# Macaron block on one core: the router's logits summed by TensorE and read by ScalarE, with reordered seams

## The chip, the cores and the metric

One core of a Trainium2 chip runs the whole program in one launch. The metric is the device time of one execution in microseconds, lower is better; of several executions the median is given.

## What is computed

A block of three parts on x of 1024 tokens by 256 channels: half a feed-forward layer, an attention layer, half a feed-forward layer, each on a layer-normalised x.

```python
x = x + 0.5 * ffn(layernorm(x))
x = x + attention(layernorm(x))
x = x + 0.5 * ffn(layernorm(x))

def ffn(x):                       # 8 experts of 176, top 2, and a shared one
    s = sqrt(softplus(x @ gate_w.T))
    _, idx = top_k(s + gate_b, 2)
    cw = sum_k one_hot(idx_k) * s[idx_k]
    y = sum_e (cw[:, e] * silu(x @ w1[e].T) * (x @ w3[e].T)) @ w2[e].T
    return y + (silu(x @ sw1.T) * (x @ sw3.T)) @ sw2.T

def attention(x):                 # 16 heads of 128, causal, linear position bias
    q, k = rmsnorm(x @ Wq), rmsnorm(x @ Wk)
    y = softmax(q @ k.T / sqrt(128) + bias) @ (x @ Wv)
    return rmsnorm(y) @ Wproj
```

## The kernel before

Tokens lie in eight blocks of 128 rows. Each operand of a product is kept as a high part, rounded to the fast 32-bit form, and a low part, the rest. ScalarE writes the high part of a PSUM bank to SBUF (`stream_hi`, `x_hi`, `pt_hi`, `values_hi`), and VectorE or GpSimd subtracts to get the low part (`stream_lo`, `x_lo`, `pt_lo`, `v_lo`). A product is then the sum of two or three cheap matmuls.

Every engine has one program in a hand-written order, and they meet at semaphores. A wait in an engine's program holds all that stands behind it.

**Stages.** A stream m (0 to 5) is one half of x, normalised, transposed by TensorE (`transpose_stream`), and split: 0 and 1 for the first feed-forward layer, 2 and 3 for attention, 4 and 5 for the second. `ffn(f)` runs twice. In it the router goes first: `logits(half)` multiplies the gate's weights `gw2` by the stream, where columns 0 to 7 of `gw2` are the gate's high part and 8 to 15 its low part, so the result has two sets of eight rows. ScalarE copies half 0 of it to `lgT` (`copy_logits`), VectorE half 1 (L890). `logits_by_token` transposes `lgT` to tokens by 16, and VectorE adds the two sets (L898, L899) to `z`. A chain of small steps on VectorE, with Abs, Exp, Ln, Ln, Exp of ScalarE between them (L616), gives the scores and the combine weights, which go through DRAM to be spread over partitions. ScalarE loads another table before it and after it. Meanwhile TensorE makes products a and b (`up`, L1206) of the first units; three banks of each are there, and the next one waits for ScalarE's silu (L603) and VectorE's gate (L869). VectorE's gate of unit 0 in the second layer (`gated(1, 0)`) stands ahead of its router steps. `back` (L1238) is the down product; `add_half` adds half of it to x.

**Weights.** `up_a` is cast by ScalarE in two parts (L678, L680) with `copy_logits(0)` between them; `up` waits for both.

**Into head 0.** `project_qkv(0, tb)` (L1182) makes q, k, v of a block; blocks 0 to 3 are made inside `ffn(0)`, blocks 4 to 7 after stream 3. ScalarE copies each to `qkv` (`qkv_row`, L593). GpSimd squares q and k of a half (`square_qk`, L485), VectorE sums (`qk_sum`, L814), ScalarE takes the reciprocal root (`qk_rsqrt`), GpSimd scales (`scale_qk`, L491), TensorE transposes (`transpose_half`, L1341), ScalarE and VectorE split (L698, L1011). GpSimd's `v_lo` of head 0 (L537) stands between squares and scaling of half 1. `body(i)` handles row blocks t = 0 to 7 of head i: `score(i, par, t + 2)` (L1282), `bias_and_min` (VectorE, L995: adds the bias, takes the minimum, writes `neg_max`), `exp` (L687), `transpose_p` (L1290), `pt_hi`, `pt_lo` (L1006), `values`, and it projects head i + 1 meanwhile. Score t needs `bias_and_min` of t - 1. In head 0 the second half of q and k is transposed at t = 1, behind both projections of that step.

**Into the second layer.** After head 15, `stay_busy(count, bank)` (L1153) puts products of the identity between real work; each makes two records. VectorE does low part 0 of stream 4, normalises half 1, then does low part 1. Two output transfers of 512 KB end the program.

## Time and profile before

| | us |
|---|---|
| median of 3 executions | 701.22 (699.3 to 702.67) |
| the profiled execution | 699.54 |
| its span, first to last instruction | 697.7 |
| mean granted TensorE clock | 0.998 |

| engine | busy us | share of the span |
|---|---|---|
| TensorE (PE) | 666.0 | 95% |
| VectorE (DVE) | 510.3 | 73% |
| ScalarE (ACT) | 464.1 | 67% |
| GpSimd (POOL) | 307.0 | 44% |

The program has four parts: the first feed-forward layer to about 99 us, the passage into head 0 to about 123 us, the heads to about 602 us, the second layer to the end. A row of the timeline gives a start, a duration, the engine and line, the operation with what it writes and reads, how many were merged, and in brackets how long the engine stood idle before it and what ended that. An idle time matters only where it is on the chain that reaches the end; starts and ends of the same chain on the four engines have to be laid beside each other. Ends of matmuls are modelled, so the distance between starts is the safer measure of one.

### The profile page before, as it was taken

What the parts mean: (1) busy time and instruction counts of PE and PEld (TensorE: products, weight loads), DVE (VectorE), ACT (ScalarE), POOL (GpSimd) and SP (SyncE); (2) the same over time, 40 slices, a digit from 0 to 9 for tenths busy, and PEclk for the clock granted to TensorE, in tenths of its full rate; (3) what the DMA queues carried; (4) which work ended last, traced back from release to release, by engine and by line L of the source; (5) the groups of instructions that cost most, each with busy time, mean ns of one, the idle gap of its engine ahead of it and who ended that gap; (6) DMA issues with size and microseconds to landing.
All of it is one profiled execution on the core that took longest, in us unless ns stands there. A gap on an engine that the chain in (4) does not pass through costs nothing.

```text
span 697.7 us, 13813 instructions
## 1 busy us (share of the span) xinstructions
PE 666.0 (95%) x4550; PEld 623.2 (89%) x4550; DVE 510.3 (73%) x1207; ACT 464.1 (67%) x1024; POOL 307.0 (44%) x193
## 2 busy tenths in 40 slices
PE   3999997899999999999999999999999998979997
PEld 2788887899999999999999999999999997958886
DVE  5756654668796877878687787868778788766654
ACT  6455756778677777868777786867778676554442
POOL 4176625535354353545345444534544430204662
PEclk9999999999999999999999999999999999999999
DMA  6292000001000000000000010000000001007500
GB/s 202 95 241 81 1 1 24 0 24 31 9 24 8 24 8 23 30 8 23 8 23 8 23 30 8 23 8 23 8 0 8 8 1 48 1 1 186 149 30 31
DMA packets 18321, 25.81 MB, mean 37 GB/s; under 512 B 2704, under 2 KB 10096, under 8 KB 18288
## 3 DMA queue, kind: packets, MB, share of 16 engines
q1 hardware_dynamic: 18288, 25.38, 12.9%
q8 instruction: 19, 0.31, 0.2%
q14 instruction: 14, 0.11, 0.1%
HBM read 24.26 MB, written 1.11 MB: 36 GB/s over the span
## 4 chain that ended last, share of the span: by engine, by line
PE 81%; DVE 8%; ACT 5%; issue 3%; POOL 2%; DMA 1%; DVEq 0%; SPq 0%; POOLq 0%; ACTq 0%
PE ps L1182 19%; PE ps L1315 14%; PE ps L1282 13%; PE ps L1206 9%; PE ps L1290 8%; PE ps L1365 6%; PE ps L1238 5%; PE ps L1341 4%; POOL ff_h L500 1%; DVE pT_lo L945 1%; DVE pT_lo L1006 1%; ACT srow L687 1%; PE ps L1192 1%; DMA qT_hi<-cw_dram 1%; ACT kT L629 1%
## 5 line engine op out<-in xcount | busy, mean ns | idle before, releaser
L1006 DVE TENSOR_TENSOR pT_lo<-ps,pT_hi 128x512 fp32r<-128x512 f32 (+1 forms) x192 | 101.7, 552 | 68.3 <-ACT pT_hi L694 68.3
L485 POOL TENSOR_TENSOR sq<-qkv 128x1024 f32<-128x1024 f32 x32 | 60.6, 1894 | 149.1 <-ACT qkv L593 149.1
L593 ACT ACTIVATE qkv<-ps 128x384 f32<-128x384 f32 x128 | 62.5, 488 | 87.5 <-PE ps L1182 85.2
L1282 PE MATMUL ps<-kT,qT_hi 128*128 128x512 f32 (+3 forms) x384 | 108.8, 364 | 6.6 <-DVE neg_max L995 3.4
L687 ACT ACTIVATE srow<-srow,neg_max 128x128 f32<-128x128 f32 (+7 forms) x128 | 99.2, 775 | 21.6 <-DVE neg_max L995 20.9
L995 DVE CUSTOM_DVE_ANT_0 srow<-ps,alibi 128x128 f32<-128x128 f32 (+7 forms) x128 | 96.3, 753 | 6.3 <-issue 6.3
L491 POOL TENSOR_TENSOR qkv<-qkv,qk_r 128x1024 f32<-128x1024 f32 x32 | 60.7, 1898 | 77.1 <-ACT qk_r L708 77.1
L694 ACT ACTIVATE pT_hi<-ps 128x512 fp32r<-128x512 f32 (+1 forms) x192 | 86.1, 483 | 8.1 <-PE ps L1290 7.5
L1315 PE MATMUL ps<-pT_lo,v_hi 128*128 128x256 f32 x320 | 90.0, 281 | 0.0
L1315 PE MATMUL ps<-pT_hi,v_hi 128*128 128x256 f32 x320 | 89.9, 281 | 0.0
L1315 PE MATMUL ps<-pT_hi,v_lo 128*128 128x256 f32 x320 | 89.9, 281 | 0.0
L1290 PE MATMUL ps<-ident,srow 128*128 128x128 f32 x576 | 85.6, 276 | 1.1 <-ACT srow L687 0.7
L1182 PE MATMUL ps<-w_hi,xT_hi 128*128 128x384 f32 x240 | 82.4, 344 | 0.8 <-DVE xT_lo L855 0.8
L1182 PE MATMUL ps<-w_lo,xT_hi 128*128 128x384 f32 x240 | 80.8, 337 | 0.0
L1182 PE MATMUL ps<-w_hi,xT_lo 128*128 128x384 f32 x240 | 80.8, 337 | 0.0
L1282 PEld LDWEIGHTS ps<-kT,qT_hi 128*128 128x128 f32 x384 | 63.0, 191 | 12.9 <-DVE neg_max L995 4.3
L1290 PEld LDWEIGHTS ps<-ident,srow 128*128 128x128 f32 x576 | 67.1, 142 | 3.4 <-ACT srow L687 0.9
L1282 PE MATMUL ps<-kT,qT_lo 128*128 128x128 f32 (+2 forms) x192 | 65.7, 342 | 0.0
L869 DVE TENSOR_TENSOR srow<-ps,ff_s 128x512 f32<-128x512 f32 x52 | 35.5, 690 | 40.7 <-ACT ff_s L603 28.5
L1315 PEld LDWEIGHTS ps<-pT_lo,v_hi 128*128 128x128 f32 x320 | 61.0, 191 | 0.0
L1315 PEld LDWEIGHTS ps<-pT_hi,v_hi 128*128 128x128 f32 x320 | 61.0, 191 | 0.0
L1315 PEld LDWEIGHTS ps<-pT_hi,v_lo 128*128 128x128 f32 x320 | 60.9, 190 | 0.0
(179 smaller groups left out, 1719.6 us busy)
## 6 DMA issues: line engine op xcount, KB each, us to landing
raw<-w_qkv SPq DMA_DIRECT2D x16, 384.0 KB, 3.0
raw<-w_proj SPq DMA_DIRECT2D x16, 128.0 KB, 2.1
qT_hi<-cw_dram SPq DMA_DIRECT2D x8, 256.0 KB, 6.6
qT_lo<-cw_dram SPq DMA_DIRECT2D x8, 224.0 KB, 5.2
raw<-w_down SPq DMA_DIRECT2D x2, 768.0 KB, 6.6
x<-x_in SPq DMA_DIRECT2D x2, 512.0 KB, 4.1
qT_lo<-cw_dram SPq DMA_DIRECT2D x8, 128.0 KB, 5.3
qT_lo<-cw_dram SPq DMA_DIRECT2D x4, 256.0 KB, 5.4
```

The lines of the kernel that those rows point to most:

```text
L485: pool.tensor_tensor(sq[:, :, :], qk, qk, ALU.mult).then_inc(s_sq, 1)
L491: pool.tensor_tensor(qk, qk, r, ALU.mult).then_inc(s_qkn, 1)
L593: act.activation(qkv[:, tb, :], ps[:, M_BANK + tb % 2, 0:3 * D], ACT.Copy).then_inc(s_row, 1)
L687: act.activation(row, row, ACT.Exp, bias=neg_max[:, par, t:t + 1], scale=-1.0, accum_out=row_sum[:, par, t:t + 1]).then_inc(s_exp, 1)
L694: act.activation(pair_part(pT_hi, t, b0, nb), chunk_bank(t, c, nb), ACT.Copy).then_inc(s_pthi, 1)
L995: dve.tensor_tensor_reduce(out=srow[:, P * ROW_AT[t]:P * ROW_AT[t] + k], in0=scores[:, score_at(t):score_at(t) + k], in1=alibi[:, par, T - ...
L1006: dve.tensor_tensor(pair_part(pT_lo, t, b0, nb), chunk_bank(t, c, nb), pair_part(pT_hi, t, b0, nb).bitcast(F32), ALU.subtract).then_inc(s_ ...
L1182: last = pe.matmul(ps[:, M_BANK + tb % 2, 0:3 * D], a[:, c, tb * P:(tb + 1) * P], b[:, c, :], start=m == 0, stop=m == last_of)
L1206: last = pe.matmul(ps[:, bank, :], weights[:, c, jt * P:(jt + 1) * P], part[:, c, half * HT:(half + 1) * HT], start=n == 0, stop=n == 3)
L1282: last = pe.matmul(out_, a[:, par, q], b[:, par, k], start=n == 0, stop=n == 2)
L1290: last = pe.transpose(ps[:, PT_BANK + (FIRST[t] + c) % 2, b * P:(b + 1) * P], srow[:, (ROW_AT[t] + b0 + b) * P:(ROW_AT[t] + b0 + b + 1) * ...
L1315: last = pe.matmul(out_, a[:, par, s, :], b[:, PAIR_AT[u] + s, first:], start=s == 0 and m == 0, stop=s == blocks - 1 and m == 2, skip_gro ...
```

## The change

- The router's two sets are summed by TensorE: the transposes of `logits_by_token` become products with `add_parts`, two 8 by 8 identities stacked, made once in `prepare_small`. ScalarE reads the sums from the bank with Abs, and copies them to `z` after Exp. VectorE's two steps go. (The chain's counts become 19 and 6.)
- `logits` goes through the high parts first, then the low parts, with a wait for each part. The first projection after stream 3 does the same.
- At the start ScalarE normalises one block, forms the factors of half 1, then the other three; VectorE prepares the gate's weights before it normalises.
- Into head 0: the values are split in two halves; VectorE squares and sums q and k of blocks 4 to 7 one by one (`first_row_squares`), in place of GpSimd's squares and one sum; VectorE takes `bias_and_min` of t = 2 ahead of the first `pt_lo`; the transposes of the second half, and ScalarE's part of them, go ahead of the projections of t = 1.
- Into the second layer: 5 `stay_busy` products in place of 10, both low parts of stream 4 ahead of normalising, product a ahead of the transposes of stream 5, product b ahead of the second logits.
- The output of the second half goes in two transfers, each after its own add.

Left out of the diff are counts of semaphores that follow from this, and views that are defined earlier.

```diff
@@ -175 +175 @@
+        add_parts = sb("add_parts", [2 * E, E])
@@ -431 +437 @@
             spread_weights(1)
-            for half in range(2):
-                sp.wait_ge(s_acc, 2 * 3 + 2 * half)
-                sp.dma_start(out[half * HT:(half + 1) * HT, :].rearrange("(b p) c -> p b c", p=P),
-                             x[:, half * HB:(half + 1) * HB, :]).then_inc(s_out, 16)
-            sp.wait_ge(s_out, 32)
+            for added, first, end in ((2, 0, HB), (3, HB, HB + 2), (4, HB + 2, TB)):
+                sp.wait_ge(s_acc, 4 + added)
+                sp.dma_start(out[first * P:end * P, :].rearrange("(b p) c -> p b c", p=P), x[:, first:end, :])\
+                    .then_inc(s_out, 16)
+            sp.wait_ge(s_out, 48)
@@ -532 +538 @@
             split_w(1, 1)
-            square_qk(0, 1)
-            pool.wait_ge(s_vhi, 1)
-            pool.tensor_tensor(v_lo[:, 0, :, :], qkv[:, :, 2 * D:3 * D], v_hi[:, 0, :, :].bitcast(F32), ALU.subtract)\
-                .then_inc(s_vlo, 1)
+            for half in range(2):
+                pool.wait_ge(s_vhi, half + 1)
+                blocks = half_blocks(half)
+                last = pool.tensor_tensor(v_lo[:, 0, blocks, :], qkv[:, blocks, 2 * D:3 * D],
+                                          v_hi[:, 0, blocks, :].bitcast(F32), ALU.subtract)
+            last.then_inc(s_vlo, 1)
             scale_qk(0, 1)
@@ -607 +615 @@
                     act.preload_act_table_set("natural_log_exp_and_others")
-                for n, (name, src, func, scale, after_dve) in enumerate((
-                        ("a", "z", ACT.Abs, 1.0, 2), ("u", "a", ACT.Exp, -1.0, 2), ("lw", "w", ACT.Ln, 1.0, 3),
-                        ("L", "sp", ACT.Ln, 1.0, 12), ("s", "L", ACT.Exp, 0.5, 14))):
+                act.wait_ge(s_logit, f + 1)
+                logits = ps[:, G_BANK, 0:TB * E]
+                act.activation(R["a"][:, :], logits, ACT.Abs).then_inc(s_rt_act, 1)
+                act.wait_ge(s_rt_act, RT_ACT * f + 1)
+                act.activation(R["u"][:, :], R["a"][:, :], ACT.Exp, scale=-1.0).then_inc(s_rt_act, 1)
+                act.activation(R["z"][:, :], logits, ACT.Copy).then_inc(s_rt_act, 1)
+                for name, src, func, scale, after_dve in (
+                        ("lw", "w", ACT.Ln, 1.0, 1), ("L", "sp", ACT.Ln, 1.0, 10), ("s", "L", ACT.Exp, 0.5, 12)):
                     act.wait_ge(s_rt_dve, base + after_dve)
-                    if n == 1:
-                        act.wait_ge(s_rt_act, RT_ACT * f + 1)
                     act.activation(R[name][:, :], R[src][:, :], func, scale=scale).then_inc(s_rt_act, 1)
@@ -670 +681 @@
             row_shifts(0)
-            normalise(0)
+            normalise(0, (0,))
             norm_factors(1)
+            normalise(0, range(1, HB))
             stream_hi(0)
@@ -736 +748 @@
+            def first_values_hi(half):
+                act.wait_ge(s_row, HB * (half + 1))
+                blocks = half_blocks(half)
+                act.activation(v_hi[:, 0, blocks, :], qkv[:, blocks, 2 * D:3 * D], ACT.Copy).then_inc(s_vhi, 1)
+
             def body(i, it, par):
@@ -745 +762 @@
                         y_hi(i - 1, 1)
+                    if t == half_steps(i)[0] == half_steps(i)[1]:
+                        second_half(i, par, 0)
+                        second_half(i, par, 1)
                     if nxt and t < HB:
@@ -784 +801 @@
             stream_hi(3)
+            first_values_hi(0)
             exp(0, 0, 0)
...
                     exp(0, 0, 1)
-            values_hi(0, 0)
+            first_values_hi(1)
             qk_rsqrt(0, 1)
@@ -821 +839 @@
                 dve.tensor_tensor(gw2[:, :, E:2 * E], gw[:, :, :], gw2[:, :, 0:E].bitcast(F32), ALU.subtract)\
+                    .then_inc(s_gw, 1)
+                dve.tensor_tensor(add_parts[:, :], ident[0:2 * E, 0:E], ident[0:2 * E, E:2 * E], ALU.add)\
                     .then_inc(s_gw, 1)
@@ -892 +912 @@
                 r = {name: tile[:, :] for name, tile in R.items()}
-                logits = ps[:, G_BANK, 0:TB * 2 * E].rearrange("p (b e) -> p b e", b=TB)
-                by_block = R["v"][:, :].rearrange("p (b e) -> p b e", b=TB)
-                dve.wait_ge(s_logit, f + 1)
-                step(dve.tensor_copy(by_block, logits[:, :, E:2 * E]))
-                step(dve.tensor_tensor(R["z"][:, :].rearrange("p (b e) -> p b e", b=TB), logits[:, :, 0:E],
-                                       by_block, ALU.add))
                 after_act(2)
...
                 step(dve.reciprocal(r["rd"], r["d"]))
-                after_act(3)
+                after_act(4)
                 step(dve.tensor_tensor(r["lw"], r["lw"], r["i"], ALU.add))
@@ -912 +926 @@
                 step(dve.tensor_scalar(r["mn"], r["z"], LN_FLOOR * float(np.log(2.0)), 0.0, ALU.add, ALU.min))
-                after_act(4)
+                after_act(5)
                 step(dve.tensor_tensor(r["L"], r["L"], r["mn"], ALU.add))
-                after_act(5)
+                after_act(6)
                 step(dve.tensor_tensor(r["b"], r["s"], gb[:, :], ALU.add))
...
@@ -972 +981 @@
                 norm_stats(m)
+            prepare_small()
             normalise(1)
-            prepare_small()
             stream_lo(0)
@@ -995 +1004 @@
                                          accum_out=neg_max[:, par, t:t + 1]).then_inc(s_ttr, 1)
+
+            def first_row_squares(tb):
+
+                dve.wait_ge(s_row, tb + 1)
+                for a in range(2):
+                    at = 2 * (tb - HB) + a
+                    part = qkv[:, tb, a * D:(a + 1) * D]
+                    last = dve.tensor_tensor_reduce(out=sq[:, tb - HB, a * D:(a + 1) * D], in0=part, in1=part, scale=1.0,
+                                                    scalar=0.0, op0=ALU.mult, op1=ALU.add,
+                                                    accum_out=qk_ss[:, 1, at:at + 1])
+                if tb == TB - 1:
+                    last.then_inc(s_qkss, 1)
@@ -1070 +1091 @@
+            def leading(i, t):
+                return isinstance(i, int) and (i, t) == (0, 0)
+
             def body(i, it, par):
...
                         bias_and_min(n, 1 - par, 1)
+                    if leading(i, t):
+                        bias_and_min(i, par, t + 2)
                     if att and t < 7:
@@ -1087 +1113 @@
                         y_lo(i, 0)
-                    if att and t < TB - 2:
+                    if att and t < TB - 2 and not leading(i, t):
                         bias_and_min(i, par, t + 2)
@@ -1121 +1147 @@
                 .then_inc(s_regroup, 1)
-            qk_sum(0, 1)
+            for tb in range(HB, TB):
+                first_row_squares(tb)
             run_heads(dve, body)
@@ -1134 +1161 @@
             norm_stats(5)
-            stream_lo(4, (0,))
+            stream_lo(4)
             normalise(5)
-            stream_lo(4, (1,))
             stream_lo(5)
@@ -1163 +1189 @@
                     pe.wait_ge(s_wlo, n + 1)
-                if isinstance(n, int) and n == 0 and tb % HB == 0:
-                    pe.wait_ge(s_xTlo, CC * (3 + tb // HB))
+                first = isinstance(n, int) and n == 0 and tb == HB
+                if isinstance(n, int) and n == 0 and tb == 0:
+                    pe.wait_ge(s_xTlo, CC * 3)
                 if isinstance(n, int) and n == 0 and HB <= tb < HB + 2:
@@ -1176 +1203 @@
                 whi, wlo = weights_of(n)
-                m = 0
-                for c in range(CC):
-                    for a, b in ((xT_hi, whi), (xT_hi, wlo), (xT_lo, whi)):
-                        last = pe.matmul(ps[:, M_BANK + tb % 2, 0:3 * D], a[:, c, tb * P:(tb + 1) * P], b[:, c, :],
-                                         start=m == 0, stop=m == last_of)
-                        m += 1
+                terms = [(c, a, b) for c in range(CC) for a, b in ((xT_hi, whi), (xT_hi, wlo), (xT_lo, whi))]
+                if first:
+                    terms = [term for part in (xT_hi, xT_lo) for term in terms if term[1] is part]
+                for m, (c, a, b) in enumerate(terms):
+                    if first:
+                        pe.wait_ge(s_xThi if a is xT_hi else s_xTlo, CC * 3 + c + 1)
+                    last = pe.matmul(ps[:, M_BANK + tb % 2, 0:3 * D], a[:, c, tb * P:(tb + 1) * P], b[:, c, :],
+                                     start=m == 0, stop=m == last_of)
                 last.then_inc(s_qkv, 1)
...
                 def logits(half):
-                    pe.wait_ge(s_gw, 2)
-                    pe.wait_ge(s_xTlo, CC * (4 * f + half + 1))
-                    for n, (c, part) in enumerate((c, part) for c in range(CC) for part in (xT_hi, xT_lo)):
-                        last = pe.matmul(ps[:, G_BANK + half, :], gw2[:, c, :], part[:, c, half_columns(half)],
-                                         start=n == 0, stop=n == 3)
+                    pe.wait_ge(s_gw, 3)
+                    for part, ready in ((xT_hi, s_xThi), (xT_lo, s_xTlo)):
+                        for c in range(CC):
+                            pe.wait_ge(ready, CC * (4 * f + half) + c + 1)
+                            last = pe.matmul(ps[:, G_BANK + half, :], gw2[:, c, :], part[:, c, half_columns(half)],
+                                             start=part is xT_hi and c == 0, stop=part is xT_lo and c == CC - 1)
                     last.then_inc(s_lgT, 1)
...
                             pe.wait_ge((s_lg0, s_lg1)[tb // HB], f + 1)
-                        last = pe.transpose(ps[:, G_BANK, tb * 2 * E:(tb + 1) * 2 * E], lgT[:, tb * P:(tb + 1) * P],
-                                            ident[0:2 * E, 0:2 * E])
+                        last = pe.matmul(ps[:, G_BANK, tb * E:(tb + 1) * E], lgT[:, tb * P:(tb + 1) * P],
+                                         add_parts[:, :], start=True, stop=True)
                     last.then_inc(s_logit, 1)
@@ -1244 +1274 @@
                 if f == 1:
+                    product(A_BANKS[0], up_a, units[0][2], 0).then_inc(s_a, 1)
                     transpose_stream(5)
-                    product(A_BANKS[0], up_a, units[0][2], 0).then_inc(s_a, 1)
+                    product(B_BANKS[0], up_b, units[0][2], 0).then_inc(s_b, 1)
                 logits(1)
-                if f == 1:
-                    product(B_BANKS[0], up_b, units[0][2], 0).then_inc(s_b, 1)
                 logits_by_token()
@@ -1398 +1431 @@
                         project_qkv(n, 2 * t + 1)
-                    if t == half_steps(i)[0] == half_steps(i)[1]:
-                        for which in (0, 1):
-                            transpose_half(1 if which == 0 else xuse(i, QB) - 1, half_bank(i, which), s_qkn, 2 * i + 2,
-                                           qk_blocks(1, 1 - which))
                     if prev and t == 3:
@@ -1432 +1461 @@
             transpose_stream(4)
-            stay_busy(10, 2)
+            stay_busy(5, 2)
             ffn(1)
...
```

## Rows read from the trace of the kernel before

**Rows 1.** Busy time by stretch: length, PE, PEld, DVE, ACT, POOL, clock, DMA.
```profile
122.00:600.00 478.00, 472.62 (x3418) 456.07 (x3419) 378.72 (x942) 350.51 (x812) 212.07 (x120) 1.00 0.05 16
610.00:615.00 5.00, 3.57 (x25) 3.05 (x24) 2.52 (x7) 2.88 (x6) 0.00 (x0) 1.00 0.00 0
615.00:620.00 5.00, 4.22 (x23) 3.04 (x22) 2.73 (x6) 2.47 (x5) 0.00 (x0) 1.00 0.01 3
620.00:625.00 5.00, 4.63 (x20) 3.38 (x18) 3.88 (x15) 1.97 (x5) 0.00 (x0) 1.00 0.00 2
```

**Rows 2.** Timeline of start and first router, all engines: start, length, idle before.
```profile
7.74 2.07 ACT L578 ACTIVATE ysq<-x,shift,rstd 128x256 f32<-128x256 f32 x4
...
10.27 1.38 DVE L847 TENSOR_SCALAR srow<-x,mv,rstd 128x256 f32<-128x256 f32 x4 [2.09 <-ACT rstd L564]
...
12.87 1.16 ACT L586 ACTIVATE xT_hi<-ps 128x512 fp32r<-128x512 f32 x2 [0.33 <-PE ps L1159]
13.10 2.47 DVE L855 TENSOR_TENSOR xT_lo<-ps,xT_hi 128x512 fp32r<-128x512 f32 x4
...
16.22 1.51 ACT L680 ACTIVATE up_a<-srow 128x1584 fp32r<-128x1584 bf16 x1
...
18.62 0.26 ACT L616 ACTIVATE r_a<-r_z 128x64 f32<-128x64 f32 x1 [0.90 <-DVE r_z L899]
...
24.98 0.50 PE L1206 MATMUL ps<-xT_hi,up_a 128*128 128x512 f32 x1 [1.12 <-ACT ff_s L603]
```

**Rows 3.** Timeline of TensorE from stream 3 to score 4 of head 0.
```profile
107.00 0.46 PE L1182 MATMUL ps<-w_hi,xT_hi 128*128 128x384 f32 x1 [0.80 <-DVE xT_lo L855]
...
117.22 0.73 PE L1282 MATMUL ps<-kT,qT_hi 128*128 128x512 f32 x2 [2.39 <-DVE neg_max L995]
...
122.93 0.62 PE L1282 MATMUL ps<-kT,qT_hi 128*128 128x384 f32 x2 [1.46 <-DVE qT_lo L1011]
```

**Rows 4.** Timeline of the other engines in the same stretch, engine by engine.
```profile
105.02 1.09 ACT L586 ACTIVATE xT_hi<-ps 128x512 fp32r<-128x512 f32 x2 [0.28 <-PE ps L1159]
...
106.87 0.28 DVE L995 CUSTOM_DVE_ANT_0 srow<-ps,alibi 128x128 f32<-128x128 f32 x1
...
107.08 0.08 DVE L995 DVE_READ_ACCUMULATOR2_ANT neg_max<- 128x1 f32 x1
...
114.39 1.22 DVE L814 TENSOR_REDUCE qk_ss<-sq 128x8 f32<-128x1024 f32 x1 [4.66 <-POOL sq L485]
...
112.46 1.90 POOL L485 TENSOR_TENSOR sq<-qkv 128x1024 f32<-128x1024 f32 x1 [5.83 <-ACT qkv L593]
114.31 2.35 POOL L537 TENSOR_TENSOR v_lo<-qkv,v_hi 128x1024 fp32r<-128x1024 f32 x1
116.62 1.90 POOL L491 TENSOR_TENSOR qkv<-qkv,qk_r 128x1024 f32<-128x1024 f32 x1
```

**Rows 5.** Timeline from head 15 to the dense part of the second layer, by engine.
```profile
608.59 2.40 PE L1153 MATMUL ps<-ident 128*128 128x128 f32 x20
612.42 0.47 PE L1192 MATMUL ps<-xT_hi,gw 128*128 128x512 f32 x1 [1.43 <-DVE xT_lo L855]
...
616.15 0.47 PE L1192 MATMUL ps<-xT_hi,gw 128*128 128x512 f32 x1 [0.78 <-DVE xT_lo L855]
...
618.19 0.66 PE L1200 MATMUL ps<-ident,qkv 16*128 16x16 f32 x8
...
625.83 0.50 PE L1206 MATMUL ps<-xT_hi,up_a 128*128 128x512 f32 x1 [1.20 <-ACT ff_s L603]
...
619.48 0.26 ACT L616 ACTIVATE r_a<-r_z 128x64 f32<-128x64 f32 x1 [2.17 <-DVE r_z L899]
...
610.29 1.38 DVE L847 TENSOR_SCALAR srow<-x,mv,rstd 128x256 f32<-128x256 f32 x4
```

**Rows 6.** DMA issues: what, count, KB each, median us from issue to landing.
```profile
raw<-w_proj SPq DMA_DIRECT2D x16, 128.0 KB, 2.1
...
out<-x SPq DMA_DIRECT2D x1, 512.0 KB, 2.9
```

27 lines of the change are left out of this document (14 added, 13 removed).

## The prediction

> **What bounds the kernel now.** I read the stretches by stage first, then the matmul engine's own gaps, then what released each gap. In the sixteen heads (122 to 600 us) TensorE is busy for 472.6 of 478 us [rows 1], and nothing in the change touches the loop over heads. So a gain can only come from the seams: the start up to the first dense matmuls, the passage from the first feed-forward stage to head 0, the passage from head 15 to the second feed-forward stage, and the output. In each seam the question is which wait ends last. TensorE's gaps there are: 1.12 us before 24.98 [rows 2]; 0.80, 2.39 and 1.46 us before 107.00, 117.22 and 122.93 [rows 3]; 1.43, 0.78 and 1.20 us before 612.42, 616.15 and 625.83 [rows 5]. After 24.98, 122.93 and 628.8 TensorE is nearly gapless, so a shift of those points is a shift of everything behind them.
>
> **Start and first router.** The path runs: statistics, normalise, transposes, high part of the transposed stream (ScalarE), low part (VectorE), logits, router chain, table load, silu, TensorE's fourth unit at 24.98. Four parts of the change lie on it.
> - ScalarE normalises one block, then forms the second half's factors, then three blocks. Four blocks took 2.07 us, so some 0.52 each [rows 2]. The factors (about 0.5 us with their waits) end near 8.8 instead of 10.2, and VectorE's normalise of half 1 (was 10.27 to 11.65) ends near 10.2. The first transposes start some 0.5 us later (10.4, was 9.96), but the second group no longer waits for VectorE; the last of them moves by about +0.25, and so the last high part ends at 14.3 (was 14.03).
> - VectorE's small preparation goes ahead of the normalise, into time in which it waited for the factors. Before, the low parts could only start at 13.10, though the first high part was there at 11.7; four of them took 2.47 to 15.57. Now each follows its high part, the last at 14.3 to 14.95: 0.6 us earlier. With the high-part matmuls first, one matmul of 0.4 us instead of four follows it, 0.7 us less. VectorE's copy of the logits (0.68) thus starts near 15.5, not 16.9.
> - TensorE sums the two sets: eight products with an 8-column moving side in place of eight transposes. The trace has no such product. The eight transposes took 0.66 us together [rows 5]; if the product goes through in two records each, as the other full-precision products of this kernel do, the added eight records cost from nothing (hidden in the pipeline) to 0.26 us each, the modelled length of one 128-column record, whose pitch is 0.12 (twenty in 2.40 us) [rows 5]. I take the pitch of the transposes, 0.07 to 0.12, and since half of the blocks run while VectorE still copies, +0.3 us on the path, between 0 and 1.
> - Two VectorE steps (0.23 each, with the hand-over some 0.5 us) leave, ScalarE reads the bank itself (Abs), and its copy of z falls between Exp and Ln, while VectorE forms w and the Ln waits for that anyway: nothing on the path; 0.26 us if that cover is gone.
>
> The logits would be ready near 17.1, but ScalarE, in its own order, still has the second up_a cast (1.51, was to 17.73 [rows 2]). The first cast follows the last high part, which is 0.25 later, the copy of logits follows at once, and the second cast ends near 17.6. Abs starts there instead of 18.62: **1.0 us**. The rest of the chain is unchanged and TensorE had 1.12 us of slack in its gap, so all of it arrives at 24.98. From there to 97 us TensorE is dense.
>
> **First feed-forward stage to head 0.** Times here are those of the kernel before, so that only this stage's own gain shows.
> - TensorE's first projection of the second half waited for both low parts (gap to 107.00, six matmuls to 108.34 [rows 3]). The four high-part matmuls now go at 106.0 to 106.8, on high parts that end at 105.6 and 106.1 [rows 4], and only two follow the last low part: done near 107.4, 0.9 us earlier, and with it the rows of the second half (last row 111.5, was 112.4).
> - The chain behind the last row is what made the two big gaps: GpSimd squares (112.46, 1.90), VectorE sums (114.39, 1.22), rsqrt, GpSimd's v_lo (2.35, in front of the scaling), scaling at 116.62 to 118.5, with the score-2 bias of VectorE queued behind the sum until 116.6 [rows 4]. The new one: VectorE squares and sums each block as it arrives. A 128x128 step of this custom form takes 0.28 and its accumulator read about 0.08 [rows 4]; a block has two, 0.6 to 0.7 us, and only the last block's lie behind the last row: 112.2. Rsqrt ends at 112.75. v_lo goes in halves (1.2 each), the second at 112.15 to 113.35, scaling 113.4 to 115.3: 3.2 us earlier. VectorE is free for score 2's bias at 112.2 (was 116.6), and it takes that ahead of the first pT_lo.
> - TensorE: scores 2 to 111.6, two projections of head 1 to 113.6, scores 3 to 114.7 without the 2.39 gap. Now the moved transposes stand in front of two projections and wait for the scaling, 0.7 us; queued behind them are projections of head 1, which the rows, squares and scaling of head 1 wait for. Transposes to 116.4, projections to 118.5, and meanwhile ScalarE and VectorE split q and k (until 118.05). Scores 4 start at 118.85 instead of 122.93, and the 1.46 gap is gone: **4.1 us** for the stage. If the squares cost double and v_lo's half takes its full 2.35, the scaling comes 1.8 us later, and the gain is 2.3; if score 4 is held by nothing else, it can't exceed the 4.65 us of the three gaps. Late next is the bias of score 4, some 0.3 us, which TensorE has other work for.
>
> **Head 15 to the second feed-forward stage.** VectorE does both low parts before it normalises half 1 (610.29 was its start [rows 5]; now 610.9), so the first logits end at 611.35, not 613.5; product a follows, the transposes of half 1 start at 612.35 (was 613.42), the high parts end at 614.0, the low parts at 614.8 (was 616.0), and with product b ahead of the second logits and high parts first, the last logit matmul ends at 615.25, not 617.3: 2.1 us. The copy ends at 615.95. The products of half 0 run during it. VectorE's gate of unit 0 (0.69) stood between the copy and its two logit steps; ScalarE now reads the bank while that runs. The logits are ready at 616.7, ScalarE's table load ends at 615.9, Abs starts at 616.75 instead of 619.48, and VectorE's w at 617.4 instead of 620.19: **2.8 us**. TensorE has three units to do (5.9 us from 616.7, to 622.6) and then waits for the silu that shifts by 2.8 too: 623.0 for 625.83. If the summing products cost 1 us, 2.1.
> Five products fewer keep TensorE busy (1.2 of 2.40 us [rows 5]); they are in its gap and cost nothing.
>
> **Output.** The last 512 KB landed 2.9 us after their issue, 128 KB pieces elsewhere in 2.1 [rows 6]. With 256 KB sent one VectorE add (0.65 us) earlier, the last piece takes between: **0.6 us**, bounds 0 and 0.8. Its extra issue lies before the last add ends.
>
> **Sum.** 1.0 + 4.1 + 2.8 + 0.6 = 8.5 us. Against the profiled execution, 699.54 (span 697.7): 691.0. The median of the three runs, 701.22, lies 1.7 above it; carried over, 692.7.
>
> **The rivals.**
> - The chain into head 0 holds: the moved transposes wait in front of the projections, for squares, v_lo or scaling that come as late as before (118.5). Then TensorE stands until 118.5, and score 4 starts near 122: this stage gives 0.9, not 4.1, and the time is 695.9. For it: four engines must hand over in time, and a new wait stands at the head of TensorE's queue. Against: the rows of the old chain add up to 3 us that are simply no longer in it. Chance 0.16.
> - The router gains little: two-record products at 0.26 us each (2 us for half the blocks and more for all), or a slow read of the bank by ScalarE, take back 1.0 at the start and 2.0 at the end: 695.7. Against it: pitch of all small products in the trace. Chance 0.11. The change not doing what it says belongs here.
> - Slower: fewer keep-busy products ahead of the second feed-forward stage, and TensorE's granted clock falls from 2.4 to 1.2 GHz when it stands. Until 625 TensorE is busy for 3.57 + 4.22 + 4.63 = 12.4 us [rows 1], which would double: 692.7 + 12.4 = 705.1; it decides from 8.5 us of work at the lower level. Against: the profile grants 1.00 in all these stretches, although TensorE stood for 1.43 us there and for 2.39 us at 117 [rows 3, 5], and the new order leaves it shorter gaps than before. The Trainium skill (TensorE: Matmul & The Clock Gate, Part 1) has the clock follow recent activity, and its Part 4 says that transposes don't count as activity in the same way; by that rule a fall is possible here, and the rows so far show none. Chance 0.05.
> - The gains add to more: gaps in head 1 and before the ends shrink as well, 690. Chance 0.05.
> - Seams that close give the time back in a wait of head 0 or 1 that I don't see, under 3.5 us of gain: about 699. Chance 0.08.
>
> **How the numbers follow.** Forecast 692.7, chance 0.55. The low end takes the larger bounds (4.65, 0.8) and half the distance between profile and median: 689.5. The high end covers either of the first two rivals with the small bounds: 697.2. What can be told from no change is 0.5%, 3.5 us. Faster: 0.55 + 0.16 + 0.11 + 0.05 = 0.87; same 0.08; slower 0.05.
>
> **What would show it.** Abs of the first router near 17.6 and TensorE's fourth unit at 24.0; scores 4 of head 0 five us earlier than 122.93 (1.0 + 4.1) with one gap of some 0.7 before the moved transposes; the span from scores 4 to head 15 unchanged; Abs to last logit matmul of the second router 1.5 us, not 2.2; the granted clock 1.00 until the output; 2.3 us from last issue to landing. Wrong would be: squares over 0.4 us each, a scaling after 116, a summing product over 0.15 at pitch, or a new gap in head 1.

## The result, and the profile after

The changed kernel takes 693.16 us (median of 4, 692.52 to 693.27) against 701.06 (median of 4 on the same chip, 699.3 to 702.67): a ratio of 0.987, 95% interval 0.984 to 0.991. The forecast was 692.7. The profiled execution takes 693.12 (span 691.2), where the sum of the prediction gave 691.0 from 699.54. So the two profiles differ by 6.4 us and not by 8.5, and the two medians by 7.9: a miss of 2.1 us in the seams, and one of 1.7 us in what was carried to the median, on the other side. The rest of this document is about these two.

The first view is again the busy time by stretch, here of the kernel after; its columns are those of [rows 1].

```profile
25.00:104.00 79.00, 77.72 (x463) 68.20 (x463) 50.98 (x83) 43.69 (x80) 40.52 (x27) 1.00 0.29 80
104.00:123.00 19.00, 17.70 (x113) 16.42 (x112) 12.18 (x46) 13.42 (x33) 8.17 (x5) 1.00 0.07 22
123.00:590.00 467.00, 463.23 (x3350) 446.92 (x3348) 371.28 (x926) 346.37 (x803) 210.53 (x118) 1.00 0.05 16
```

The same three stretches of the kernel before, with the same bounds, had 78.49, 13.84 and 463.23 us of TensorE. The passage into head 0 is filled, the heads are untouched, and the stretch from 25 to 104 us, which the prediction called dense, is 0.8 us emptier than it was.

The timeline of start and first router, to be laid beside [rows 2]:

```profile
8.11 0.14 DVE L837 CAST gw<-gw 128x16 fp32r<-128x16 f32 x1
...
8.46 0.11 DVE L841 TENSOR_TENSOR gw<-gw 128x16 fp32r<-128x16 f32 x1
...
8.81 1.38 DVE L867 TENSOR_SCALAR srow<-x,mv,rstd 128x256 f32<-128x256 f32 x4 [0.18 <-ACT rstd L572]
...
14.07 0.60 ACT L594 ACTIVATE xT_hi<-ps 128x512 fp32r<-128x512 f32 x1 [0.26 <-PE ps L1185]
...
15.98 0.57 ACT L605 ACTIVATE qkv<-ps 16x512 f32<-16x512 f32 x1
16.46 1.50 ACT L692 ACTIVATE up_a<-srow 128x1584 fp32r<-128x1584 bf16 x1
18.59 0.22 ACT L620 ACTIVATE r_a<-ps 128x64 f32<-128x64 f32 x1 [0.62 <-PE ps L1230]
...
16.10 0.68 DVE L910 COPY qkv<-ps 16x512 f32<-16x512 f32 x1 [0.70 <-PE ps L1222]
...
16.60 1.95 PE L1230 MATMUL ps<-add_parts,qkv 16*128 16x8 f32 x16 [0.54 <-ACT qkv L605]
```

VectorE's small steps and its normalise come near where the prediction put them (the normalise ends at 10.19). But the last high part ends at 14.67, not 14.3, and the second `up_a` cast, which was to be the bound, at 17.96. ScalarE then waits another 0.62 us, for TensorE: the sixteen records of the summing products take 1.95 us at a steady pitch of 0.12, where eight transposes took 0.66 [rows 5]. Nor are half of them hidden, as the prediction had it: ScalarE's copy of half 0 stands behind its first `up_a` cast and ends at 16.55, VectorE's copy of half 1 ends at 16.78, so nearly all sixteen run behind both copies. Abs is where it was, 18.59 for 18.62, and the fourth unit starts at 24.77 for 24.98.

Between there and 104 us, the timeline of SP's queue and TensorE's only new gap:

```profile
29.24 0.51 SPq L403 DMA_DIRECT2D cw_dram<-cw_row  x1
...
32.05 2.67 SPq L411 DMA_DIRECT2D qT_hi<-cw_dram  x6
...
39.16 0.39 PE L1268 MATMUL ps<-pT_hi,kT 128*128 128x256 f32 x1 [0.92 <-DVE pT_lo L954]
```

The combine weights' write is issued 0.21 us earlier than before (29.24 for 29.45), but the first transfer that reads them back, which waits for that write to land, is issued 2.81 us behind it, where before it was 1.83 (31.28). What hangs on it, GpSimd's weighing and TensorE's down product, is then late: transposes of stream 3 start at 104.74, 0.41 us later than before.

The passage, TensorE and then VectorE and GpSimd, answering to [rows 3] and [rows 4]:

```profile
115.85 1.09 PE L1370 MATMUL ps<-ident,qkv 128*128 128x128 f32 x8 [0.81 <-POOL qkv L497]
...
119.12 0.60 PE L1311 MATMUL ps<-kT,qT_hi 128*128 128x384 f32 x2
...
112.16 0.29 DVE L1014 CUSTOM_DVE_ANT_0 sq<-qkv 128x128 f32<-128x128 f32 x1
112.37 0.08 DVE L1014 DVE_READ_ACCUMULATOR2_ANT qk_ss<- 128x1 f32 x1
112.38 0.55 DVE L1004 CUSTOM_DVE_ANT_0 srow<-ps,alibi 128x384 f32<-128x384 f32 x1
...
112.65 1.29 POOL L544 TENSOR_TENSOR v_lo<-qkv,v_hi 128x512 fp32r<-128x512 f32 x1 [4.25 <-ACT v_hi L754]
113.90 1.90 POOL L497 TENSOR_TENSOR qkv<-qkv,qk_r 128x1024 f32<-128x1024 f32 x1
```

The sum of squares is ready 0.1 us behind the last square, the scaling starts at 113.90 (forecast 113.4, on a start of the stage that lay 0.41 earlier), and the three gaps of [rows 3] have become one of 0.81. Scores 4 start at 119.12, 3.81 earlier; measured from stream 3, which is 0.41 late, the stage gives 4.2. The transposes behind head 15 start at 590.88 for 594.78, 3.90 earlier: nothing of it is given back in 470 us of heads.

The second router, against [rows 5]:

```profile
611.40 1.95 PE L1230 MATMUL ps<-add_parts,qkv 16*128 16x8 f32 x16
...
619.57 0.50 PE L1236 MATMUL ps<-xT_hi,up_a 128*128 128x512 f32 x1 [0.42 <-ACT ff_s L611]
...
613.39 0.22 ACT L620 ACTIVATE r_a<-ps 128x64 f32<-128x64 f32 x1 [1.50 <-PE ps L1230]
...
613.93 0.20 DVE L916 TENSOR_SCALAR r_w<-r_u 128x64 f32<-128x64 f32 x1 [1.15 <-ACT r_u L622]
```

Here too ScalarE waits for the products (1.50 us, of it 1.2 behind the copy of the logits, which ends at 612.19). w is at 613.93 for 620.19, 6.26 earlier, so this seam gives 2.36. The last adds start at 686.79 for 693.07, and the span ends 6.5 earlier, so the output gives 0.2. The terms of the two profiles, in order of time, are then 0.2 (start), -0.6 (25 to 104 us), 4.2 (passage), 0.1 (heads), 2.4 (second router) and 0.2 (output): 6.5.

### The profile page after: what moved, and what is told of

Read it like the earlier page. It is cut to its first block, busy times and chain, and to the rows that moved or that the text cites. A ratio compares the mean times of both kernels' runs of the same rounds, so it can differ in the third digit from the quotient of the medians.

```text
span 691.2 us, 13830 instructions
## 1 busy us (share of the span) xinstructions
PE 667.0 (97%) x4556; PEld 624.9 (90%) x4556; DVE 510.7 (74%) x1219; ACT 464.4 (67%) x1027; POOL 305.0 (44%) x193
## 3 DMA queue, kind: packets, MB, share of 16 engines
HBM read 24.26 MB, written 1.11 MB: 37 GB/s over the span
## 4 chain that ended last, share of the span: by engine, by line
PE 85%; DVE 6%; ACT 4%; issue 2%; DMA 1%; POOL 0%; DVEq 0%; SPq 0%; ACTq 0%; POOLq 0%
PE ps L1212 19%; PE ps L1344 14%; PE ps L1311 14%; PE ps L1236 11%; PE ps L1319 8%; PE ps L1268 7%; PE ps L1394 6%; PE ps L1370 4%; DVE pT_lo L1027 1%; PE ps L1185 1%; ACT srow L699 1%; DVE bn L851 1%; DVE x L1090 1%; DMA qT_hi<-cw_dram 1%; PE ps L1230 1%
## 5 line engine op out<-in xcount | busy, mean ns | idle before, releaser
L491 POOL TENSOR_TENSOR sq<-qkv 128x1024 f32<-128x1024 f32 x31 | 58.7, 1894 | 144.6 <-ACT qkv L601 144.6
```

What stands on the lines that cost most here:

```text
L491: pool.tensor_tensor(sq[:, :, :], qk, qk, ALU.mult).then_inc(s_sq, 1)
```

## The experiments

Where not said otherwise each kernel is the changed one with one edit, and a time is a median. Medians of the kernel before were 703.12 (23 executions), 702.19 (23), 701.89 (7) and 702.15 (11) in the four groups in which the kernels ran; each ratio is against its own group. The changed kernel was repeated in the first group alone, so a difference to it is between two chips for the second group (one record each, the held cast, the start alone, the squares on GpSimd) and the fourth (the last kernel); the third ran on the chip of the first.

**The changed kernel again**, to see what varies.

> The changed kernel, unchanged, for a second profile beside the next runs. The first profile had a TensorE gap of 0.92 us at 39.16 and the spread transfers issued 2.81 us after the write of the combine weights (1.83 in the kernel before). Theory A, the landing of that write varies from run to run: the distance of the two issues differs again, and the gap with it. Theory B, the change causes it (the weights are written 0.2 us earlier and meet other transfers): the distance stays at 2.8 and the gap at 0.9. Time 693 by both, give or take 0.5.

Measured 693.3 (692.23 to 693.68, 6 executions), ratio 0.986 (0.982 to 0.990). In this profile the write and the first read are issued 2.26 us apart (30.02 and 32.28), and the gap in front of the down product is 0.41. So the 2.81 was this execution's landing. Laid beside the profiles of all kernels below that change the changed kernel: with 1.82 us between the two issues the gap is 0.46 to 0.53 in four and none in one, and with 2.81 to 2.97 it is 0.92 to 1.11. (1.96 and 2.26 go with 0.25 and 0.41, but in these two profiles TensorE was also slowed before, see the last section.) A late landing thus costs some 0.5 us. Another 0.5 stands in profiles with an early landing too, where the kernel before has no gap. The traces show where it comes from. The gap waits for VectorE's low part of the first weighed product, which reads two operands from SBUF. Here it is with GpSimd's step beside it, first in the kernel before, then in the headline profile of the changed kernel:

```profile
37.54 0.68 DVE L945 TENSOR_TENSOR pT_lo<-ysqT,kT 128x512 fp32r<-128x512 f32 x1
37.57 1.80 POOL L500 TENSOR_TENSOR ff_h<-qT_hi,srow 128x512 f32<-128x512 f32 x1 [0.77 <-issue]
...
38.06 1.05 DVE L954 TENSOR_TENSOR pT_lo<-ysqT,kT 128x512 fp32r<-128x512 f32 x1
...
37.27 1.28 POOL L506 TENSOR_TENSOR ff_h<-qT_hi,srow 128x512 f32<-128x512 f32 x1
```

In the first pair VectorE starts 0.03 us ahead and takes 0.68; GpSimd's weighing of the next product takes 1.80, for the usual 1.30. In the second GpSimd is ahead, and VectorE takes 1.05. In the kernel with the late transposes (below) GpSimd is ahead by 0.05 us (36.70 and 36.75), and VectorE takes 1.80. Over all fourteen profiles the low part takes 0.68 in three, and these have no gap; in the other eleven GpSimd's weighing starts ahead of it, it takes 1.05 to 1.80 and ends some 0.55 us behind GpSimd's end, and ten of them have the gap. So this half is a collision of VectorE and GpSimd, and less than 0.1 us can decide which is held. This is read from the traces; no run moves it on purpose.

**The router's two sets by transposes and VectorE's steps**, as before, at both routers.

```diff
-  pe.matmul(ps[:, G_BANK, tb * E:(tb + 1) * E], lgT[:, tb * P:(tb + 1) * P], add_parts[:, :], start=True, stop=True)
+  pe.transpose(ps[:, G_BANK, tb * 2 * E:(tb + 1) * 2 * E], lgT[:, tb * P:(tb + 1) * P], ident[0:2 * E, 0:2 * E])
```

> The changed kernel with the router's old steps: transposes of both sets, two VectorE steps, Abs from z. Theory A, the eight products cost sixteen records at 0.12 us and give back what the two steps saved: this kernel reaches VectorE's first chain step 0.4 us earlier in the first layer (ScalarE's second weight cast, ending at 17.96, is what Abs waits for) and 0.2 later in the second, so it is within 0.5 us of the changed one, rather faster: 692.8. Theory B, of the forecast, the sum on TensorE is worth 0.3 us in the first and 0.7 in the second layer: 694.1.

Measured 692.5 (691.91 to 692.79, 6), ratio 0.985 (0.981 to 0.989), 0.8 us under the changed kernel of the same group. Its timeline:

```profile
16.41 0.66 PE L1233 MATMUL ps<-ident,qkv 16*128 16x16 f32 x8 [0.66 <-ACT qkv L605]
...
16.26 1.51 ACT L689 ACTIVATE up_a<-srow 128x1584 fp32r<-128x1584 bf16 x1
17.68 0.24 ACT L624 ACTIVATE r_a<-r_z 128x64 f32<-128x64 f32 x1
```

Now Abs follows the cast at once, at 17.68, as the prediction had it (17.6), and the unit is at 24.00 (forecast 24.0), 0.77 earlier than in the changed kernel's profile and 0.57 earlier than in that of the kernel with late transposes (24.57), whose logits came at the same time. So the bound named there was right for this kernel, and it is the headline edit that puts itself behind it. In the second layer both forms come out alike: from the transposes behind head 15 to w it is 23.03 us here and 23.05 in the changed kernel. There the added products cost what VectorE's two steps and its gate in front of them cost.

**The products in one record each**: `lgT` and `add_parts` in the fast 32-bit form, which drops low bits of the logits.

```diff
-  add_parts = sb("add_parts", [2 * E, E])
+  add_parts = sb("add_parts", [2 * E, E], F32R)
-  lgT = flat[0:2 * E, T:2 * T]
+  lgT = qT_lo[0:2 * E, 0, :]
```

> The changed kernel with the transposed logits and the stacked identities rounded to the fast 32-bit form (logits lose low bits), so that each summing product is one record. Theory A, the two records of the full-precision product are what ate the router's gain: eight records end 1.0 us earlier, the first layer gains 0.6 of it (ScalarE's weight cast is next, at 18.0), the second 1.0: 691.7. Theory B, the small products cost by count of instructions or by weight load, whatever their form: 693.2.

Measured 691.44 (690.93 to 692.29, 4), ratio 0.985 (0.982 to 0.987).

```profile
16.84 0.60 PE L1230 MATMUL ps<-add_parts,qT_lo 16*128 16x8 f32 x4
...
17.68 0.60 PE L1230 MATMUL ps<-add_parts,qT_lo 16*128 16x8 f32 x4 [0.24 <-DVE qT_lo L910]
```

Eight records, still some 0.12 apart (the first of a group starts the row, the last ends 0.60 later). Halving their number moves Abs from 18.59 to 18.32, although VectorE's copy came 0.85 us later in this profile (it ends at 17.63 for 16.78): from its end to Abs it is 0.69 us for 1.81. The second Abs, against head 15, moves by some 0.5 us. So it is the count of records at this pitch that costs, and no single slow one.

**The router's change alone, on the kernel before.**

> The kernel before with only the router's new steps (products with two stacked identities, read by ScalarE, two VectorE steps fewer). Theory A: nothing in the first layer (sixteen records end at 18.8, Abs starts there, 18.6 before, but a step is saved behind it), 0.4 us lost in the second, where all sixteen follow product b: 701.4 where the kernel before has 701.0. Theory B: 1.0 us gained in all, 700.0.

Measured 706.45 (702.73 to 710.0, 12), ratio 1.005 (1.002 to 1.008): the headline edit by itself is a loss of 0.5%, 3.3 us by the medians, and more than its products explain. VectorE and GpSimd in its timeline:

```profile
10.31 2.62 DVE L853 TENSOR_SCALAR srow<-x,mv,rstd 128x256 f32<-128x256 f32 x4 [2.09 <-ACT rstd L565]
12.85 1.47 DVE L823 CAST gw<-gw 128x16 fp32r<-128x16 f32 x1
...
14.54 2.69 DVE L827 TENSOR_TENSOR gw<-gw 128x16 fp32r<-128x16 f32 x1
...
11.28 3.02 POOL L463 CAST up_b<-alibi 128x1584 fp32r<-128x1584 bf16 x2 [8.48 <-DMA alibi<-w_up_b]
```

The same stretch of the kernel before:

```profile
11.95 1.22 DVE L823 TENSOR_TENSOR gw<-gw 128x16 fp32r<-128x16 f32 x1
...
11.64 2.95 POOL L462 CAST up_b<-alibi 128x1584 fp32r<-128x1584 bf16 x2 [8.84 <-DMA alibi<-w_up_b]
```

Steps that take 1.38, 0.14 and 0.11 us in the changed kernel take 2.62, 1.47 and 2.69 beside GpSimd's casts, and each ends within 0.15 us of the end of the GpSimd instruction beside it (12.78, 14.29 and 17.20). In these two profiles the amount caught goes with the landing of `w_up_b`: GpSimd started at 11.28 here, and at 11.64 in the kernel before, whose only long step was L823, 1.22 us. The low parts start 4.1 us later than before (17.23 for 13.10), and the combine weights are written 6.3 us later (35.74 for 29.45), nearly all of this profile's 6.4. The 2.2 us between are TensorE's: behind a wait of 3.69 us its logit matmuls start 0.43 us apart and not 0.23, the summing products come on top, and behind them the granted clock falls to 0.50. Why this kernel is caught more often than the kernel before isn't shown; `add_parts` is one more VectorE step in the row (17.15, 0.15 us). VectorE's low parts of the streams, which read one operand from PSUM, keep their 0.69 beside the same cast in the changed kernel. This agrees with the Trainium skill (SBUF — State Buffer, Who interferes with whom), by which a VectorE instruction with two SBUF inputs, or a cast or tensor_scalar in its two-port mode, blocks against a GpSimd instruction that reads SBUF.

**Is that overlap what spreads the kernel before?** Two kernels, each the kernel before with one edit. In the first GpSimd's cast waits for VectorE's preparation:

```diff
+  pool.wait_ge(s_gw, 2)
   pool.wait_ge(s_in_b, 16)
```

> The kernel before with one wait added: GpSimd's casts of up_b and of the down weights wait until VectorE has prepared the gate's weights, so the two don't run at the same time. Nothing else moves. Theory A: the spread goes, 700 us in all executions, although a wait was added. Theory B: as the kernel before, 703, or slower by what the casts come later.

In the second only the start is as changed (ScalarE's normalise split, VectorE's preparation ahead of its normalise):

> The kernel before with only the start part (one block normalised ahead of the factors of half 1, VectorE's preparation ahead of its normalise). Seen so far: the kernel before spreads from 698.7 to 707.9 us, the changed one from 692.2 to 693.7, and in a profile of a slow execution VectorE's SBUF-to-SBUF steps at 12.85 and 14.54 took 1.47 and 2.69 us for 128x16 elements while GpSimd's cast ran. Theory A, that overlap makes the spread, and the part moves those steps ahead of the cast: all executions within 1.5 us, median 699.0. Theory B, the spread comes from elsewhere (DRAM, clock): median and spread as before, less 0.5: 702.

The first measured 700.55 (698.72 to 701.44, 12), ratio 0.997 (0.995 to 0.999), the second 701.18 (699.8 to 702.88, 12), ratio 0.999 (0.997 to 1.000). Of the 23 executions of the kernel before in that group (700.65 to 706.29) nine were above 703; of these two kernels' 24 none. Five of the nine also have a mean granted clock of 0.990 or 0.991, where the two kernels' 24 have 0.995 to 0.999. VectorE's three steps in the first, and the cast behind them:

```profile
11.66 0.17 DVE L820 CAST gw<-gw 128x16 fp32r<-128x16 f32 x1
...
12.04 0.11 DVE L824 TENSOR_TENSOR gw<-gw 128x16 fp32r<-128x16 f32 x1
...
12.22 2.96 POOL L463 CAST up_b<-alibi 128x1584 fp32r<-128x1584 bf16 x2 [9.42 <-DVE gw L824]
```

An added wait made the kernel faster, by 0.3%. That the long tail comes from this overlap is shown as far as it vanishes with it in both ways; how much of it is VectorE's stall and how much a clock that falls behind it isn't, since no profile of a tail execution of the kernel before itself was taken. What stays is as telling: with the cast held the median is still 1.8 us above the profiled execution (698.72), which is the only one of twelve at a granted clock of 0.999; the other eleven have 0.996 to 0.998 and take 700.12 to 701.44. The start part has no other gain that its median shows: its profile has the unit at 25.10, no earlier than before's 24.98. That profile also shows what a lower clock costs in the passage into head 0:

```profile
118.00:120.00 2.00, 2.00 (x8) 1.91 (x8) 1.04 (x4) 0.84 (x4) 0.81 (x1) 0.62 0.02 4
```

Behind the gap of 2.39 us the clock is at 0.62 and then at 0.53 until 122, and from scores 3 to scores 4 it is 7.27 us (117.50 to 124.77) for the 5.71 of the kernel before.

**The passage into head 0 as before**, all of it.

> The changed kernel with the whole passage into head 0 as before (GpSimd squares and one sum, v_lo whole, transposes of the second half behind both projections of t = 1, score 2's bias behind the first low part, first projection in the old order). Theory A: the passage gives 4.3 us in the profile and nothing gives it back, so this kernel is 4.3 slower than the changed one: 697.3. Theory B, the passage's gain is partly made by what stands around it (a later start leaves the same waits): under 3 us, 696.

Measured 697.17 (696.46 to 698.85, 10), ratio 0.992 (0.989 to 0.995): 3.9 over the changed kernel of its group, against 4.1 forecast for the stage. The gaps of 0.80, 2.39 and 1.46 us are back, to the hundredth [rows 3]. Its two halves apart:

```diff
-  for tb in range(HB, TB): first_row_squares(tb)      # VectorE
+  qk_sum(0, 1)
+  square_qk(0, 1)                                     # GpSimd, ahead of v_lo
```

> The changed kernel with the squares and sums of blocks 4 to 7 back on GpSimd and in one VectorE sum; halves of v_lo, early bias and early transposes stay. Theory A, the chain behind the last row carries the passage's gain: scaling ends near 118.1 instead of 115.8, the moved transposes hold TensorE 3 us instead of 0.8, scores 4 start near 121.7 instead of 119.1: 2.6 us slower than the changed kernel, 695.9. Theory B, the squares were covered and the order of waits is what counts: under 1 us, 693.8.

```diff
-  if t == half_steps(i)[0] == half_steps(i)[1]: transpose_half(...)   # ahead of the projections of t = 1
   project_qkv(n, 2 * t + 1)
+  if t == half_steps(i)[0] == half_steps(i)[1]: transpose_half(...)
```

> The changed kernel with the transposes of the second half of head 0's q and k put back behind both projections of t = 1 (TensorE and ScalarE); squares, values and the order of the bias as changed. Theory A (the moved transposes are a small part of the passage, since the squares carry it; they only spare score 4 the two projections in front of the transposes, of which some 0.8 us is standing time now): scores 4 near 119.5 to 120.5 instead of 119.12, the time 693.2 to 694.5. Theory B (the order of TensorE carries the passage as much as the squares): scores 4 near 121.5, the time 695.5 to 696.

Squares back on GpSimd: 696.63 (694.93 to 696.87, 4), ratio 0.993 (0.990 to 0.995), so 3.3 above 693.3, but between chips, and with a granted clock of 0.991 to 0.995 in three of the four; the profile, at 1.000, has 2.4 by scores 4 (121.52 for 119.12) and 2.3 by the last adds. Transposes back behind the projections: 694.46 (693.74 to 695.86, 4), ratio 0.988 (0.982 to 0.995), so 1.2 slower, and scores 4 at 119.61 although stream 3 was 0.56 earlier (104.18), which is 1.05 by the profile. TensorE's gaps in the first, GpSimd's chain, and the one gap of the second:

```profile
118.24 1.09 PE L1370 MATMUL ps<-ident,qkv 128*128 128x128 f32 x8 [1.62 <-POOL qkv L497]
...
111.97 1.90 POOL L491 TENSOR_TENSOR sq<-qkv 128x1024 f32<-128x1024 f32 x1 [4.91 <-ACT qkv L602]
113.82 2.51 POOL L545 TENSOR_TENSOR v_lo<-qkv,v_hi 128x512 fp32r<-128x512 f32 x2
116.28 1.90 POOL L497 TENSOR_TENSOR qkv<-qkv,qk_r 128x1024 f32<-128x1024 f32 x1
```

```profile
119.61 0.62 PE L1311 MATMUL ps<-kT,qT_hi 128*128 128x384 f32 x2 [1.81 <-DVE qT_lo L1032]
```

The squares carry more than half of the passage, since in GpSimd's queue they push values and scaling back by 2.4 us. The move of the transposes turns a gap of 1.81 in front of scores 4 into one of 0.81 in front of the transposes. The two make 3.5 of the 4.2 us; the rest (order of the first projection, halves of v_lo, early bias) wasn't taken apart.

**No products that keep TensorE busy** ahead of the second layer.

```diff
   transpose_stream(4)
-  stay_busy(5, 2)
```

> The changed kernel with none of the five products that keep TensorE busy ahead of the second feed-forward stage. Theory A (they stand in a gap and the granted clock doesn't depend on them): clock 1.00 from 600 to 685 us, the time 692.9 to 693.6, the gap in front of the next real work longer by some 1.2 us. Theory B (the slower rival of the prediction: without them the clock falls from 2.4 to 1.2 GHz in this passage): a granted clock under 0.9 there and a time over 695, up to 705.

Measured 693.12 (692.64 to 693.94, 4), ratio 0.986 (0.980 to 0.992). The stretch from 605 us, in which the changed kernel has them:

```profile
605.00:610.00 5.00, 4.24 (x20) 2.83 (x20) 3.58 (x13) 3.92 (x8) 0.00 (x0) 1.00 0.00 0
```

TensorE stands 0.7 us more, the granted clock is 1.00 (2.4 GHz) over all of 600 to 685 us, the time is the same. So these products did nothing for the clock in this profile; the clock did fall in this region in two profiles that have all five of them (last section).

**The second half's output in one transfer**, as before.

```diff
-  for added, first, end in ((2, 0, HB), (3, HB, HB + 2), (4, HB + 2, TB)):
+  for added, first, end in ((2, 0, HB), (4, HB, TB)):
```

> The changed kernel with the output of the second half in one transfer of 512 KB after its last add, as before. Theory A (the split gives what the two profiles showed, the prediction's term mis-sized): 0.2 us slower, 693.4, end of the span 0.1 to 0.4 later against the last add. Theory B (the prediction's 0.6 us is right and the profile after had a slow landing by chance): last add to end 4.6 us and more, against 4.0, the time 693.8.

Measured 694.1 (693.5 to 694.43, 4), ratio 0.987 (0.981 to 0.993): 0.8 above the changed kernel's 693.3 on the same chip. From the start of the last adds to the end of the span it is 5.0 us here (687.09 to 692.1), 4.4 in the changed kernel (686.79 to 691.2), 4.6 in the kernel before. Over all fourteen profiles it is 4.6 to 5.0 in the five with one transfer (median 4.7) and 4.0 to 4.4 in the nine with two (median 4.3). So the split gives some 0.3 us, and 0.2 to 0.6 by single pairs. (This kernel's profile also drew the latest landing of the combine weights, 2.97 us.)

**A version better than both**: the router's sets as before, and in GpSimd's queue the scaling of half 1 ahead of the second half of v_lo, with a semaphore of its own for v_lo's first half, since ScalarE's first row of head 1 needs that alone.

```diff
       last = pool.tensor_tensor(v_lo[:, 0, blocks, :], ...)
+      if half == 0:
+          last.then_inc(s_vfirst, 1)
+          scale_qk(0, 1)
   last.then_inc(s_vlo, 1)
-  scale_qk(0, 1)
```

> A version meant to be better than both kernels: the changed kernel with the router's sets transposed and summed by VectorE as before, and GpSimd's scaling of q and k of half 1 of head 0 ahead of the second half of the low values (ScalarE's first row of head 1 waits for the low values of the first half alone). Theory A (in the passage TensorE's 0.81 us in front of the moved transposes is what the low values cost the scaling): scaling starts at about 113.0 instead of 113.9 relative to the changed kernel's times, the gap goes or shrinks to 0.1, and the time is 0.6 to 0.9 us under the 692.5 of the kernel with the old router alone: 691.6 to 691.9. Theory B (another wait takes the gap's place, score 4 for its second bias or the row of head 1 for the bank): no change against it, 692.3 to 692.7.

Measured 691.48 (691.06 to 693.56, 6), ratio 0.985 (0.981 to 0.990): 1.7 us under the changed kernel's median and 1.0 under the kernel with the old router alone, both on other chips. By the profiles it is 0.8 in the passage: 13.61 us from stream 3 to scores 4 (103.95 to 117.56) for 14.41 with the old router alone (103.54 to 117.95).

```profile
112.32 1.90 POOL L498 TENSOR_TENSOR qkv<-qkv,qk_r 128x1024 f32<-128x1024 f32 x1 [4.70 <-ACT qk_r L725]
114.17 1.28 POOL L545 TENSOR_TENSOR v_lo<-qkv,v_hi 128x512 fp32r<-128x512 f32 x1
```

Scaling now waits for its roots alone, and TensorE has no gap left in the passage: the 0.81 us (0.84 in the kernel with the old router alone) were v_lo's.

## Why the prediction was right, and where it was wrong

- **What bounds it**: right. The gain came from the seams alone; the heads' 467 us have the same 463.23 us of TensorE before and after.
- **Start and first router (1.0)**: wrong, 0.2. The failed step is the third, the summing products. The pitch was right, 0.12, the upper of the two taken, but it was charged as +0.3 us, with half of the products run while VectorE copies. Sixteen records at 0.12 are 1.95 us, 1.3 more than the transposes, and the cover was gone: the change itself made VectorE's copy earlier (16.10 for 16.91) and ScalarE's, behind its first cast, later (15.98 for 15.73), so both end before the products have well begun, and these outlast the cast that was named as bound by 0.6. With the old router 0.6 to 0.8 of the term returns. A smaller slip is in the first step: the last high part came 0.6 later than before, not 0.25.
- **"All of it arrives at 24.98. From there to 97 us TensorE is dense"**: arrival right, density wrong. The landing of the combine weights lies between, a DMA wait whose length changes from one execution to the next, and the profile after drew a long one. TensorE's gap of 0.92 there is about half that, and half VectorE's low part held by GpSimd's weighing, which also stands where the landing is short; the cost is 0.6 us. The prediction had shifted everything behind 24.98 by one number, without a look at the one transfer in between.
- **Passage (4.1)**: right, 4.2, and 3.9 by the kernel without it. The squares took 0.29 and 0.08 as forecast, the one gap 0.81 for 0.7. Where the text leaned on the order of TensorE and on GpSimd's chain alike, the profiles put 2.4 us on the squares and about 1.1 on the transposes. The first two rivals had this chain holding (not seen) and the products taking the gain back: the second happened at the start almost in full, 0.8 of its 1.0, and at the end by 0.4 of 2.0, by the number of records and not by its 0.26 us for each.
- **Second layer (2.8)**: mechanism right, 2.4. It is the same mis-sized term; "if the products cost 1 us, 2.1" was nearer. With the old router this seam takes as long (23.03 us for 23.05), so the gain here is all of the order of VectorE's and TensorE's work.
- **Output (0.6)**: 0.2 in the headline profiles, 0.6 against the kernel that differs in the transfer alone, 0.3 over all profiles. Inside its bounds of 0 and 0.8, and half its size.
- **From the profile to the median (+1.7)**: wrong, 0.04. The distance was no offset of the measurement. One part of it is VectorE's wait behind GpSimd's cast at the start: holding the cast takes 1.6 us off the median (700.55 for 702.19), of which 0.8 shows in the profile too (698.72 for 699.54). The change moves VectorE's steps 3 us ahead of that cast. The prediction had this edit as 0.6 us of re-ordering and did not see the stall in the 1.22 us that a 128x16 step took. The larger part stays when the cast is held, 1.8 us, and goes with the granted clock; in the old passage such a fall cost 1.6 and 1.5 us in the two profiles that caught one. In the two kernels with the new passage and the old router all twelve executions have a clock of 0.998 to 1.000, and the medians lie 0.6 above the profile and 0.1 below it. With the old passage put back alone, four of ten executions have less than 0.995, and none of the changed kernel's six on that chip. That closing the gaps of the passage takes this part away is likely by these numbers, and not shown: the clock is no single run's only difference.
- **Slower by the clock**: a fall of the size named, 12.4 us, did not happen, and without any keeping-busy products it did not either. Falls of some 4 us did, and at the second router they cost nothing (last section).
- **The range**: its low end, 689.5, does not follow from the terms named for it. 692.7 less 0.55, 0.2 and 0.85 is 691.1. The measured time is inside either way.

That 692.7 met 693.16 is therefore in part two errors that cancel: 2.1 us too much in the seams, 1.7 too much carried to the median. That they nearly cancel is luck.

## What to carry to other kernels

Count the records of a small product and multiply by their pitch before it is called cheap: moving 0.5 us of VectorE's work to TensorE cost 1.3 us there, on the same chain. If a tiny VectorE step lasts ten times its size beside a GpSimd step that reads SBUF, move it out of the overlap, if need be by holding GpSimd back; it takes spread off as well as time. And ask what the gap between a profile and the median consists of before carrying it over, the granted clock of each execution first: a change can remove that too.
